# Value tiles every fourth piece, first loads shared by two queues, stores awaited in the attention

**Profiler page.** One profiled execution on the slowest core, in us unless ns is written; L12 is line 12 of the kernel. 1 busy time (PEld: TensorE's weight loads), 2 busy tenths in 40 slices (PEclk: granted clock), 3 DMA queues, 4 the chain that ended last, 5 costly groups with the idle time before them and its releaser, 6 DMA issues. The chain is left out here.

```text
span 4391.3 us, 73220 instructions
## 1 busy us (share of the span) xinstructions
PE 3958.3 (90%) x28512; PEld 1942.5 (44%) x28512; DVE 3388.1 (77%) x5997; ACT 2883.5 (66%) x5460; POOL 245.6 (6%) x192
## 2 busy tenths in 40 slices
PE   5799999879999897999988999879999987999988
PEld 3333333433333483333346678733333343333347
DVE  5899999479999557999943324469999946999954
ACT  2388888528888633888852323318888861888864
POOL 2000000100000111000010000020000012000012
PEclk8899999979999998999998989979999997999999
DMA  5200000130000003000000010040000004000000
GB/s 176 94 13 13 9 13 9 45 110 13 17 13 13 24 25 112 17 13 14 13 12 30 1 41 1 11 145 9 13 13 12 10 20 136 13 13 16 14 16 29
DMA packets 79367, 143.90 MB, mean 33 GB/s; under 512 B 15629, under 2 KB 33614, under 8 KB 76715
## 3 DMA queue, kind: packets, MB, share of 16 engines
q1 hardware_dynamic: 71144, 119.66, 8.5%
q10 hardware_dynamic: 7878, 19.57, 1.6%
HBM read 94.90 MB, written 44.27 MB: 32 GB/s over the span
## 5 line engine op out<-in xcount | busy, mean ns | idle before, releaser
L943 DVE TENSOR_REDUCE at_mpart<-at_mxp 128x1 f32<-128x512 f32 (+1 forms) x4174 | 2669.1, 705 | 137.4 <-PE at_mxp L785 125.9
L908 ACT ACTIVATE at_probs<-at_scores 128x512 f32<-128x512 f32 (+1 forms) x4377 | 2327.0, 603 | 340.8 <-PE at_scores L811 328.0
L785 PE MATMUL at_mxp<-kst,qst 62*128 62x512 f32 x4352 | 1470.5, 451 | 98.9 <-PEq L474 60.1
L811 PE MATMUL at_scores<-qst,kst 64*128 64x512 f32 (+1 forms) x4377 | 1465.5, 436 | 0.4 <-ACT at_probs L908 0.4
L825 PE MATMUL at_acc<-at_probs,at_vst 128*32 128x256 f32 (+3 forms) x13320 | 1326.3, 470 | 141.6 <-ACT at_probs L908 117.2
L811 PEld LDWEIGHTS at_scores<-qst,kst 64*128 64x128 f32 (+1 forms) x4377 | 687.9, 184 | 970.0 <-ACT at_probs L908 851.4
L785 PEld LDWEIGHTS at_mxp<-kst,qst 62*128 62x128 f32 x4352 | 672.9, 190 | 178.6 <-DVE at_mpart L943 89.7
L825 PEld LDWEIGHTS at_acc<-at_probs,at_vst 128*32 128x32 f32 (+1 forms) x13320 | 264.4, 108 | 723.6 <-ACT at_probs L908 392.9
L1092 DVE RECIPROCAL op_rd<-op_po 128x16 f32<-128x16 f32 x80 | 18.7, 234 | 209.8 <-PE op_po L1045 209.5
L1786 DVE TENSOR_TENSOR ex_hid_low<-ctxT,ex_hid_high 128x512 fp32r<-128x512 f32 x56 | 38.7, 691 | 139.0 <-ACT ex_hid_high L1721 139.0
L890 ACT COPY at_vst<-at_scores 128x256 f32<-128x256 f32 (+1 forms) x71 | 26.5, 373 | 179.2 <-PE at_scores L835 179.2
(11 more groups left out here) (233 smaller groups left out, 3808.8 us busy)
## 6 DMA issues: line engine op xcount, KB each, us to landing
q_parts<-pj_parts SPq DMA_DIRECT2D x40, 512.0 KB, 3.9
qst<-q_parts SPq DMA_DIRECT2D x300, 64.0 KB
k_parts<-pj_parts SPq DMA_DIRECT2D x34, 512.0 KB, 3.3
qst<-q_parts SPq DMA_DIRECT2D x300, 32.0 KB
kst<-k_parts ACTq DMA_DIRECT2D x12, 400.2 KB
kst<-k_parts SPq DMA_DIRECT2D x12, 400.2 KB
kst<-k_parts ACTq DMA_DIRECT2D x8, 512.0 KB
kst<-k_parts SPq DMA_DIRECT2D x8, 512.0 KB
```

Source lines behind the costliest of these rows:

```text
L785: last = pe.matmul(mxp[:, n % 4, 0:width], qst[rows, u % QRING, i, qt * P:(qt + 1) * P], kst[rows, g, i, key:key + width], start=True, sto ...
L811: return pe.matmul(score_bank(h)[0:r, :], kst[rows, U % NG, j // 2, s * P:s * P + r], qst[rows, U % QRING, j // 2, :], start=True, stop=True)
L908: nc.scalar.activation(probs[0:r, G % 2, order[h], :], score_bank(h)[0:r, :], ACT.Exp, scale=1.0 / DH ** 0.5).then_inc(s_p.sem, 1)
L943: nc.vector.reduce_max(mpart[:, u % 2, e:e + step, i * QT + qt, part], mxp[:, n % 4:n % 4 + step, 0:whole[part][1]], AX).then_inc(s_mt.sem ...
```

**Starting point.**

- median of three runs: 4400.55 us (4389.74 to 4403.58)
- the profiled execution's own time: 4393.13 us
- its span: 4391.3 us
- PE busy: 3958.3 us (90%)
- DVE busy: 3388.1 us (77%)
- ACT busy: 2883.5 us (66%)
- mean granted TensorE clock: 0.955
- maximum of pieces, DVE L943: x4174, 2669.1 us
- value tiles, PE L835, as a cause of ScalarE's idle time at L890: 179.2 us

**Reference program.**

```python
q = _rope((xn @ q_w.T).reshape(B, L, N_HEADS, HEAD_DIM))      # rope in two of five
k = _rope((context @ k_w.T).reshape(B, L_ctx, N_HEADS, HEAD_DIM))
v = (context @ v_w.T).reshape(B, L_ctx, N_HEADS, HEAD_DIM)
scores = jnp.einsum('bqhd,bkhd->bhqk', q, k) * scale
w = jax.nn.softmax(scores, axis=-1)
out = jnp.einsum('bhqk,bkhd->bqhd', w, v)
```

**Patch.** Value tiles come behind every fourth piece (HG is 4). SyncE issues one key load behind each of the stores 6 to 13, and ScalarE one query load behind each of the jobs 6 to 13. The projection phase no longer ends with a wait for its stores; SyncE, ScalarE and GpSimd wait for them at the start of the attention, TensorE and VectorE do not.

```diff
--- before.py
+++ after.py
@@ -486,14 +486,26 @@
         stored = len(split) > 0
         paired = [f for f in range(NF) if isinstance(feature_jobs[f][5], tuple)]
 
+        if stored:
+            kst, qst, nk, masked = operands
+            NK = -(-nk // CH)
+
+        def wait_for_stores(engine, first):
+            for r in range(R):
+                engine.wait_ge(s_slot[r].sem, s_slot[r].at(16 * len(range(r, first, R))))
+
         @block.sync
         def _(sp):
             for f in split:
                 n = feature_jobs[f][2]
                 sp.wait_ge(s_sp.sem, s_sp.at(f + 1))
                 sp.dma_start(feature_jobs[f][4], parts[:, f % R, :, 0:n].bitcast(F32)).then_inc(s_slot[f % R].sem, 16)
-            for r in range(min(R, len(split))):
-                sp.wait_ge(s_slot[r].sem, s_slot[r].at(16 * len(range(r, len(split), R))))
+                early = f - (NK + 2)
+                if early == 0:
+                    wait_for_stores(sp, NK)
+                    sp.wait_ge(s_zero.sem, s_zero.at(2))
+                if 0 <= early < LOADS:
+                    load_keys(m, sp, kst, 0, nk, m.sig["k_in0"], range(early, early + 1))
 
         @block.gpsimd
         def _(pool):
@@ -623,30 +635,20 @@
                 act.wait_ge(s_pr.sem, s_pr.at(f + 1))
                 nc.scalar.copy(feature_jobs[f][5][0], ps[:, f % 4, 0:feature_jobs[f][2]]).then_inc(s_p1.sem, 1)
             lag = 2 if rope else 0
-            if stored:
-                kst, qst, nk, masked = operands
-                NK = -(-nk // CH)
-
-            def stored_until(f):
-                for r in range(min(R, f + 1)):
-                    act.wait_ge(s_slot[r].sem, s_slot[r].at(16 * len(range(r, f + 1, R))))
 
             for i in range(NF + lag):
                 if rope and i < NF:
                     take_feature(act, i)
                 if stored and 0 <= i - lag < NF:
                     first_part(i - lag)
-                    early = i - lag - (NK + 1)
-                    if 0 <= early < 4:
-                        if early == 0:
-                            stored_until(NK - 1)
-                            act.wait_ge(s_zero.sem, s_zero.at(2))
-                        load_keys(m, act, kst, 0, nk, m.sig["k_in0"], range(2 * early, 2 * early + 2))
-                        if early == 3:
-                            stored_until(NK)
-                            if masked:
-                                load_mask(m, act, kst, qst, nk, m.sig["constants"])
-                            load_queries(m, act, qst, 0, m.sig["q_in0"])
+                    early = i - lag - (NK + 2)
+                    if early == 0:
+                        wait_for_stores(act, NK + 1)
+                        act.wait_ge(s_zero.sem, s_zero.at(2))
+                    if 0 <= early < LOADS:
+                        load_queries(m, act, qst, 0, m.sig["q_in0"], range(early, early + 1))
+                    if masked and early == LOADS:
+                        load_mask(m, act, kst, qst, nk, m.sig["constants"])
 
     s_w.advance(16 * nload)
     for s in (s_pr, s_tk):
@@ -743,6 +745,11 @@
                 return score_turn(h) - 3
             return score_turn(h - 7) if h - LAST >= 7 else score_turn(LAST - 1)
         block = ctx.enter_context(nc.Block())
+        s_stored = [m.sig[f"stored{r}"] for r in range(4)]
+
+        def wait_stores(engine):
+            for s in s_stored:
+                engine.wait_ge(s.sem, s.at(0))
 
         @block.sync
         def _(sp):
@@ -758,6 +765,7 @@
                                  m.m_scratch[U % 2, :, e * HP * QT:(e + 1) * HP * QT, :].rearrange(
                                      "a (h i) q -> a h (i q)", h=HP)).then_inc(s_mi.sem, 16)
 
+            wait_stores(sp)
             load_keys(m, sp, kst, 1, nk, s_k[1])
             for u in range(1, QRING):
                 load_queries(m, sp, qst, u, s_q[u % QRING])
@@ -844,7 +852,7 @@
                     pe.wait_ge(s_tk.sem, s_tk.at(KT))
                     turn(0)
                 take_piece(n)
-                if n % 3 == 2 and t < KT:
+                if n % HG == HG - 1 and t < KT:
                     project_v(t)
                     t += 1
             assert t == KT
@@ -884,6 +892,7 @@
                 act.wait_ge(s_av.sem, s_av.at((U + 1) * KT))
                 nc.scalar.copy(m.attn[:, g * T + c * CH:g * T + (c + 1) * CH], acc[:, :]).then_inc(s_acc.sem, 1)
 
+            wait_stores(act)
             for t in range(KT):
                 r = tile_rows(nk, t)
                 act.wait_ge(s_pr.sem, s_pr.at(t + 1))
@@ -960,6 +969,7 @@
 
         @block.gpsimd
         def _(pool):
+            wait_stores(pool)
             nc.gpsimd.memset(vst[:, :, :, DH:2 * DH], 1.0).then_inc(s_ones.sem, 1)
             if vb is not None:
                 for t in range(KT):
```

**Effect.** Change in run time: -1.6%.

The kernel after takes 4326.70 us (median of four runs, 4324.58 to 4329.42) where the kernel before took 4395.18 us in the same comparison: 68.5 us less, ratio 0.9843, 95% interval 0.9822 to 0.9863. The profiled execution has a span of 4327.6 us against 4391.3 us and a mean granted clock of 0.965 against 0.955.

What follows compares the result with a forecast made beforehand. The prediction saw two serial stretches, prologue and projection's end, five times each, with the main loop waiting for the prologue. 4400.5 - 30 (prologues) - 13 (projection ends) = 4357 us, range 4335 to 4380 us.

Steps and rivals of the forecast that it cites:

- 30 us for the prologues: Prologues of the five attentions: moving value tiles saves 6.9 us with 2048 keys (twice), 5.5 us with 1601 (three times).
- The forecast's own figures for 1601 keys: Prologue with 1601 keys: 39 and 31 pieces before against 52 and 18 after, 5.5 us less.
- 13 us forecast: Projection's end: TensorE no longer waits for the last store, spread loads soften the DMA stall; 2.5 us a phase.
- the main loop waits for the prologue: Each attention: the main loop waits for the prologue, so all of the 30 us prologue gain should show.
- the bytes stay and the loads end later: Projection phase: spreading loads softens the full-DMA stall, but moves the same bytes and ends the loads later; no separate size.
- the feared cost of key loads in the same queue as the stores: Rival, projection phases: delayed landings and an unfinished last key load cost 10 us each, 4420 us; slower by over 0.3%: 0.04.

**Why the forecast of 4357 us was too slow.**

The kernel after took 4326.7 us, 68.5 us less than before; the forecast was 43 us less, with a range from 4335 to 4380 us, which the result misses by 8 us on the fast side. The direction was right, two terms were not.

**The main cause** is the place of the value tiles. In the prologue of each attention TensorE multiplies pieces of queries and keys, VectorE takes the maximum of two pieces with one instruction, and TensorE projects a tile of 128 values behind every third piece (before) or fourth piece (after). With only the tiles moved behind every fourth piece, in the kernel before, the time fell by 49.8 us (ratio 0.9881, interval 0.9863 to 0.9900), and the five prologues went from 265.3 to 216.6 us. Behind every third piece, every second tile falls between the two pieces of a pair, VectorE waits for it, and TensorE then waits for VectorE's banks. Behind every fourth piece it never does. A split pair also costs TensorE itself time. The kernel gives the two pieces of a pair different halves of the rows, and the traces show them starting 0.004 us apart and taking together what one takes alone: in the kernel after a pair starts at 142.01 us and the tile behind it at 142.44 us, 0.43 us later, and in the kernel before a piece on its own takes as long:

```profile
943.29 0.50 PE L785 MATMUL at_mxp<-kst,qst 62*128 62x512 f32 x1 [0.63 <-DVE at_mpart L943]
943.72 1.13 PE L835 MATMUL at_scores<-v_weights,ctxT 128*128 128x256 f32 x4
```

With the tile one piece earlier, still one in four, the kernel took 4505.5 us, 178.8 us more than the kernel after; so the place decides at equal spacing. Spacing is a second condition: with a tile behind every pair of pieces the kernel took 4361.5 us, as a pair and a tile take TensorE 1.49 us against 1.15 us of VectorE.

**The term that was mis-sized: 30 us for the prologues, measured 48.7 us with the tiles alone and 47.6 us in the kernel after.** The forecast took 0.75 us a piece with tiles every third piece and 0.60 us with tiles every fourth, both thought at full clock, and gave 253.0 us before and 222.4 us after. Against the traces, 12.3 us were missed on the side before and 4.7 us on the side after (5.8 with the tiles alone). (The forecast's own figures for 1601 keys differ by 5.6 us, not by the 5.5 it took, which changes little.) Before, 0.75 us a piece holds only at full clock (2.4 GHz). At half clock three pieces and a tile take 3.15 us, 1.05 us a piece, as the timeline of the second attention before has it:

```profile
917.14 1.22 PE L785 MATMUL at_mxp<-kst,qst 62*128 62x512 f32 x3
...
918.29 2.07 PE L835 MATMUL at_scores<-v_weights,ctxT 128*128 128x256 f32 x4
...
920.29 1.22 PE L785 MATMUL at_mxp<-kst,qst 62*128 62x512 f32 x3
```

There TensorE sets the pace, with no wait in these rows. Three pieces take it 1.15 us (917.14 to 918.29), as long as four do at half clock in the kernel after (898.92 to 900.07), so the same 3.15 us carry four pieces once the tile stands behind a pair. Over the five prologues, 60.0 us of the stretches from first piece to last tile were at half clock. The forecast read its pace from the first attention, which had only 5.0 us of it; the second had 21.0 us. The three prologues with 1601 keys took 47.6, 49.4 and 52.5 us with 4.9, 11.3 and 21.0 us of it, 0.3 us more for each; by that rate the 35 us beyond five times 5.0 account for some 10.6 of the 12.3 us (an estimate). Executions of the kernel before bear it out: they range from 4384.67 us at a mean granted clock of 0.958 to 4406.12 us at 0.950, which is 21 us for some 70 us more at half clock. With the tiles alone 23.0 us are left. After, the pace is 0.57 us a piece, since VectorE never pauses, not 0.60.

Why the half clock grew shorter is shown only as far as this: it follows the pattern of TensorE's work inside the prologue. In the four kernels with tiles behind every fourth piece, whatever their loads and waits, it is 23.0 to 28.9 us; with tiles behind every third it is 60.0 us in the kernel before and 57.5 us with only loads and waits moved; with the tile inside the pair it lasts through all five prologues. What in the pattern decides stays open. With the tile inside the pair TensorE's idle times in the repeating loop are no longer than 0.96 us each, and in the second attention before the clock stood at half for 21 us in which the profile shows TensorE with no idle time at all (stretch, its length, busy time of PE, PEld, DVE, ACT, POOL, granted clock, DMA share, GB/s):

```profile
914.10:935.00 20.90, 20.90 (x52) 11.56 (x53) 10.97 (x10) 2.24 (x6) 3.23 (x1) 0.50 0.59 156
```

The Trainium skill, page "TensorE: Matmul & The Clock Gate", section "A second HAM failure mode: psum-queue depth-cycling", reports a bf16 kernel that cycles through PSUM banks, where short idles between groups of matmuls made the clock oscillate. With the tile inside the pair the pieces cycle through four banks too, with short idles; here, though, the granted clock did not oscillate but stood at 0.50 for all 88 us of the first prologue, and that measurement decides.

**The projection's end: 13 us forecast, 18.9 us measured, by another way than the first one named.** The forecast took 2.5 us a phase for two things together: the first piece would start sooner behind the last low part, as TensorE no longer waits for the last store, and spread loads would soften the stall in which DMA is full. The gap between last low part and first piece did not shrink at all: 23.7 us before, 24.5 us after, over five phases. The projection phases themselves shrank, from 230.8 to 211.1 us. Three kernels, the one after and two that differ from it in one thing, show how this comes out. With only the wait for the stores put back into the kernel after, the gap is 37.7 us and the kernel 15.4 us slower, so not waiting is worth 13 to 15 us. With only the key loads put back on ScalarE, two behind each of the jobs 5 to 8, the gap is 7.1 us but the projection 229.9 us, and the kernel takes 4327.06 us, no different. So moving the key loads took 19 us from the projection and gave 17 us back as a later landing of the last key load: the same bytes compete with the stores, early or late. In the kernel before, waiting for the stores hid this choice, since the gap could not be shorter than the last store's landing (in the first phase it landed at 134.01 us and the first piece started at 134.68 us). The Trainium skill, page "DMA: Bandwidth & Descriptors", section "Issuing engines are not separate DMA queues", says that DMAs issued by ScalarE and SyncE run on the same 16 engines and interleave. The trace agrees: with the key loads put back on ScalarE, a store that SyncE issued beside them at 94.63 us landed 12.1 us later, and one at 86.50 us, with no load beside it, 2.7 us later.

**What held:** that the main loop waits for the prologue, so that its gain shows in full (main loops 2809.7 us before, 2812.3 after); that the bytes stay and the loads end later (143.90 MB in both kernels; in the first phase the last of the eight key loads went out at 117.45 us instead of 103.41 us); and that the feared cost of key loads in the same queue as the stores (4420 us) is not there: ScalarE's casts waited for landing stores 58.4 us in all five phases after and 57.2 us before.

Left open: what the query loads, one a job instead of eight in a row, bring by themselves. No kernel ran with them alone; with the key loads back the projection is within 1 us of before (229.9 and 230.8), which leaves them little. The key loads' own share with the old waits was not run as such either; the kernel with the wait put back has projection and gap of 249.8 us together against 254.5 before. The lengths of half clock come from one profiled execution of each kernel.

**What to carry to other kernels.**

When a consumer takes blocks in pairs, put side work behind whole pairs, the more so when the two blocks of a pair run side by side on TensorE, and count on either clock level whether producer and side work fit under the consumer's time. Read the pace of a stretch at both clock levels and in every repetition, not in one: here the first of five had 5.0 us of half clock and the second 21.0. Where a wait is removed at the end of a phase, look for what lands next; moving loads later only pays as long as they are not what the next phase then waits for.

**What the runs showed of the hardware.**

The same TensorE work can stay at half clock for a whole stretch or not by its order alone: 0.50 over the 76 us from first piece to last tile of the first attention with the tile inside the pair, and with the tile one piece later, in the kernel after:

```profile
126.40:164.00 37.60, 33.33 (x130) 17.65 (x130) 35.84 (x32) 5.58 (x15) 3.51 (x1) 0.94 0.43 114
```

0.94 over 37.6 us. With the low clock went repeated idle times of TensorE of under 1 us there, but in the kernel before the clock also stood at 0.50 for 20.9 us in which TensorE was busy throughout, so the clock can stay there without any. Two matmuls of 62 rows on different halves of the array's rows start 0.004 us apart and take the time of one (0.43 us at full clock). Stores of 512 KB that land 2.7 us after their issue when alone (issued at 88.5 us, landed at 91.2 us in the first phase after) landed 7 to 9 us after it when key loads shared the DMA engines (issued at 109.6, landed at 117.5 us).
